# Expert loop of an adaLN transformer block: eight gather buffers instead of four, and GpSimd's loop unrolled with its index columns read where they lie

## The chip, the cores and the metric

The kernel runs on one core of a Trainium2 chip. A core has five engines that run their own instruction streams and meet on semaphores: TensorE (PE in the profile; its weight loads are PEld), VectorE (DVE), ScalarE (ACT), GpSimd (POOL) and SyncE (SP), which here only issues transfers. SBUF is the memory on the core, PSUM holds TensorE's results, DRAM is outside. The metric is the device time of one execution in microseconds (us), lower is better.

## The reference

One block of a diffusion transformer over 4 batches of 1024 tokens of width 512. What matters here is its second half, a mixture of 64 experts with six choices per token:

```python
h = _layernorm(x) * (1 + cb) + sb
x = x + gb * (y + shared)                   # y: routed experts, summed per token
# E, K, H, F = 64, 6, 512, 192 ; CAP = 96 rows per expert
buf = zeros((E, CAP + 1, H)).at[se, slot].set(h[tok])[:, :CAP]
hid = silu(einsum('ech,ehf->ecf', buf, w_gate)) * einsum('ech,ehf->ecf', buf, w_up)
out = einsum('ecf,efh->ech', hid, w_down)
y = segment_sum(out[se, pos] * w, tok)
```

For each expert 96 token rows are gathered, sent through gate, up and down products, weighted, and added to the rows of the output.

## The kernel before, in words

Attention, norms, the router and the shared expert run batch by batch in a loop over four batches. They end at about 1600 us, with `idu`, a table in SBUF of 96 x 64 token indices, one column per expert. After that comes the expert loop, to which the change is confined. The work of an expert e is spread over all engines, each with its own hand-written order, and every buffer's reuse is a semaphore wait:

- **SP** loads the expert's weights from DRAM into one of four buffers: 768 KB for gate and up (`weg`), 384 KB for down (`wed`).
- **POOL** issues two indirect transfers. `gather` (L767) brings the 96 rows of `htab` that the index column names into `gath`; `scatter` (L777) adds the 96 weighted rows `ye` to the output. Before each, the index column is copied out of `idu` into a small tile of its own (`idg` L764, `ids` L771), and POOL waits for that copy. The scatter of e waits for the semaphore `ye` (its rows are ready) and for `sc` (the scatter of e - 1 has landed). The gather that reuses a buffer waits for `ye` of the expert that used it last.
- **PE**, in this order for expert e: `gate_up(e)` (L1433, 12 matmuls), `turn_x(e + 1)` (L1646, four transposes of `gath`; waits for that gather), `down(e - 1)` (L1662), a small product for the gate of the residual (L1667), `turn_h(e)` (L1674).
- **ACT** copies the turned rows (`gt`, L878), rounds the weights (`wgs`, L898), takes the tanh (L904) and two copies out of PSUM (`gbs` L885, `hte` L891).
- **DVE**, in this order: one-hot column (L1353), `gated(e)` (L1359, L1362), `rows_low(e + 1)` (L1377), `weighted(e - 1)` (L1370), which makes `ye` in one of two buffers, and `weights_low(e + 2)` (L1382), which subtracts the rounded weights from the weights: two inputs in SBUF, 128 x 1536 elements. `weighted(e)` waits for the down product, for `gbs`, and for `sc`, that is until the scatter of e - 2 has landed and its `ye` buffer is free.

In POOL's loop the gather of expert n + 4 stands ahead of the scatter of n + 1, that is right behind the scatter of n.

Of the kernel before, what the change touches and what calls it, by code (L numbers as in the profile page):

```python
# [11 lines left out]
U32 = mybir.dt.uint32  # L12

P = 128
B, S, D = 4, 1024, 512
# [8 lines left out]
E, TOPK, F = 64, 6, 192  # L24
# [63 lines left out]
def beside(n):  # L88
# [140 lines left out]
    "ic": "index column for the gather",  # L229
# [18 lines left out]
    "is": "index column for the sum",  # L248
# [3 lines left out]
def build(nc, x, wqkvo, bq, bk, bv, bo, gate_w, bias, w_gu, w_dn, ws_gu, ws_dn, c_t, wmod, out):  # L252
# [10 lines left out]
    with ctx:  # L263
# [4 lines left out]
        def at(name, off, shape, dt=F32):  # L268
            return nc.alloc_sbuf_tensor_at(name, shape, dt, offset=base + off)
# [120 lines left out]
        NW = 4  # L390
        weg = [at(f"weg{n}", 6 * KiB * n, [P, KT, 2 * F]) for n in range(NW)]
        wed = [at(f"wed{n}", 24 * KiB + 4 * KiB * n, [FH + 1, 2, D]) for n in range(NW)]
        gath = [at(f"gath{n}", 48 * KiB + 2304 * n, [CAP, HW]) for n in range(NW)]
# [9 lines left out]
        idg = [at(f"idg{n}", 78 * KiB + 32 * n, [CAP, 1], U32) for n in range(NW)]  # L403
        ids = [at(f"ids{n}", 78 * KiB + 32 * NW + 32 * n, [CAP, 1], U32) for n in range(NW)]
# [20 lines left out]
        s_we, s_wd, s_ga = ([s[f"{x}{n}"] for n in range(4)] for x in ("we", "wd", "ga"))  # L425
# [242 lines left out]
        def _(pool):  # L668
# [91 lines left out]
            def gather(e, r, reused):  # L760

                if reused:
                    pool.wait_ge(s["ye"], e - (NW - 1))
                pool.tensor_copy(idg[r][:, :], idu[:, bass.ds(e, 1)]).then_inc(s["ic"], 1)  # L764
                pool.wait_ge(s["ic"], e + 1)
                pool.sem_inc(s["pas"], 1)
                pool.indirect_dma_start(gath[r][:, :], None, htab, bass.IndirectOffsetOnAxis(ap=idg[r][:, :], axis=0)).then_inc(  # L767
                    s_ga[r], 16)

            def scatter(e, r, first):  # L770
                pool.tensor_copy(ids[r][:, :], idu[:, bass.ds(e, 1)]).then_inc(s["is"], 1)  # L771
                pool.wait_ge(s["is"], e + 1)
                pool.wait_ge(s["ye"], e + 1)
                if not first:
                    pool.wait_ge(s["sc"], e * 16)
                pool.sem_inc(s["pas"], 1)
                pool.indirect_dma_start(out, bass.IndirectOffsetOnAxis(ap=ids[r][:, :], axis=0), ye[r % 2][:, :], None,  # L777
                                        compute_op=ALU.add).then_inc(s["sc"], 16)
# [6 lines left out]
            for e in range(NW):  # L785
                gather(e, e, False)
            scatter(0, 0, True)

            with pool.Fori(0, (E - NW) // NW) as k:
                for r in range(NW):  # L790
                    gather(k * NW + (r + 4), r, True)
                    scatter(k * NW + (r + 1), (r + 1) % NW, False)
            for e in range(E - NW + 1, E):
                scatter(e, e % NW, False)
# [144 lines left out]
        def _(dve):  # L939
# [425 lines left out]
            def weighted(e, r, early):  # L1365
                dve.wait_ge(s["dne"], e + 1)
                dve.wait_ge(s["gbs"], e + 1)
                if not early:
                    dve.wait_ge(s["sc"], (e - 1) * 16)
                dve.scalar_tensor_tensor(out=ye[r % 2][:, :], in0=pC[0:CAP, r % 2, :], scalar=gath[r % 4][:, bass.ds(e + D, 1)],  # L1370
                                         in1=gbs[r % 2][:, :], op0=ALU.mult, op1=ALU.mult).then_inc(s["ye"], 1)
# [23 lines left out]
            with dve.Fori(0, (E - NW) // NW - 1) as k:  # L1395
                for r in range(NW):
                    e = k * NW + (r + 3)
                    ohcopy(e, r + 3, False)
                    gated(e, r + 3, False)
                    rows_low(k * NW + (r + 4), r + 4)  # L1400
                    weighted(k * NW + (r + 2), r + 2, False)
                    weights_low(k * NW + (r + 5), r + 5)
            for e in range(E - NW - 1, E):
                ohcopy(e, e, False)
                gated(e, e, False)
                if e + 1 < E:
                    rows_low(e + 1, e + 1)
                weighted(e - 1, e - 1, False)
                if e + 2 < E:
                    weights_low(e + 2, e + 2)  # L1410
# [4 lines left out]
        def _(pe):  # L1415
# [227 lines left out]
            def turn_x(e, r, uses):  # L1643
                pe.wait_ge(s_ga[r % 4], uses)
                for k in range(KT):
                    last = pe.transpose(pB[:, r % 2, k * CAP:(k + 1) * CAP], gath[r % 4][:, k * P:k * P + P],  # L1646
                                        ident[0:CAP, 0:CAP])
                last.then_inc(s["xte"], 1)
# [37 lines left out]
            with pe.Fori(0, (E - NW) // NW) as k:  # L1686
                for r in range(NW):
                    e = k * NW + (r + 3)
                    gate_up(e, r + 3)
                    turn_x(k * NW + (r + 4), r + 4, k * 16 + 16 * ((r + 4) // 4 + 1))  # L1690
                    down(k * NW + (r + 2), r + 2, False, k * 16 + 16 * ((r + 2) // 4 + 1))
                    turn_h(e, r + 3, False)
# [48 lines left out]
```

## Time and profile before

| | |
|---|---|
| median of 3 runs | 2136.38 us (2132.69 to 2136.63) |
| profiled execution, first to last instruction | 2135.2 us; 1.2 us under the median |
| expert loop, first to last scatter | 1630.13 to 2124.12 us |
| PE busy | 1743.3 us (82%) |
| DVE busy | 1357.5 us (64%) |
| ACT busy | 753.2 us (35%) |
| POOL busy | 483.0 us (23%) |
| DMA | 299.57 MB, mean 140 GB/s |

The profile is one execution taken by the hardware profiler, and the file of times has the runs, not this execution's own time beside its span. Busy shares are means over the attention stage and the expert loop together, which have different limits. The expert loop is read from its own stretch.

### The profile page before, as it was taken

Reading aid. Unit: us, or ns where it says so; the run is one execution under the profiler, and the core shown is the slowest. Engines: PE = TensorE matmul, PEld = TensorE weight load, DVE = VectorE, ACT = ScalarE, POOL = GpSimd, SP = SyncE. Lnnn points to the kernel's source line nnn. Section 1 sums busy time; section 2 is a strip of 40 time slices with the busy share of each in tenths; the row PEclk is TensorE's granted clock in tenths of the full one; section 3 lists DMA queues with packets and bytes.
Section 4 is the critical chain, followed back from the end, with each engine's and each line's share of the span. In section 5 each row is a group of like instructions: output and inputs, shape, how many; then the busy total and the mean of one; then the engine's idle time right before and its main releaser. Section 6 shows DMA issues by size and latency. Waiting matters only on the chain. (4 is left out here: it accounts for less than half of the span.)

```text
span 2135.2 us, 28747 instructions
## 1 busy us (share of the span) xinstructions
PE 1743.3 (82%) x9301; PEld 1055.7 (49%) x9301; DVE 1357.5 (64%) x3430; ACT 753.2 (35%) x1440; POOL 483.0 (23%) x476
## 2 busy tenths in 40 slices
PE   4399998879999987999998789998806777777875
PEld 0275444667544566744456674445604444444443
DVE  3556877755687875668787566878684444454443
ACT  2314554231455323145531314552103333343332
POOL 2000102410001331000133000013303444444443
PEclk9699999899999998999999999999957878798777
DMA  8684213148322214833321573421135777787774
GB/s 353 261 220 128 61 71 110 65 169 213 105 61 108 87 49 184 213 90 81 112 78 45 195 202 81 121 75 75 59 102 144 200 194 194 199 215 209 202 188 94
DMA packets 105408, 299.57 MB, mean 140 GB/s; under 512 B 23591, under 2 KB 24243, under 8 KB 99223
## 3 DMA queue, kind: packets, MB, share of 16 engines
q1 hardware_dynamic: 94012, 271.17, 40.4%
q0 software_dynamic: 11264, 26.75, 7.0%
q8 instruction: 71, 1.16, 0.2%
q14 instruction: 61, 0.49, 0.1%
HBM read 221.85 MB, written 75.47 MB: 139 GB/s over the span
## 5 line engine op out<-in xcount | busy, mean ns | idle before, releaser
L1141 DVE CUSTOM_DVE_ANT_0 pD<-pD,mask 128x512 f32<-128x512 f32 (+3 forms) x512 | 284.5, 577 | 86.6 <-PE pD L1479 83.5
L847 ACT ACTIVATE p_buf<-pA 128x512 f32<-128x512 f32 (+3 forms) x512 | 242.4, 498 | 225.9 <-PE pA L1499 137.9
L722 POOL TENSOR_TENSOR od<-od,tmp 128x512 f32<-128x512 f32 x32 | 41.1, 1283 | 902.0 <-DVE tmp L1172 902.0
L1495 PE MATMUL pA<-q_stk,k_stk 97*128 97x512 f32 (+3 forms) x512 | 199.1, 413 | 1.6 <-ACT p_buf L847 1.6
L1479 PE MATMUL pD<-k_stk,q_stk 97*128 97x512 f32 (+3 forms) x512 | 189.3, 389 | 2.8 <-DVE mx L1141 2.3
L1433 PE MATMUL pA<-wgs,gt 128*96 128x384 f32 x768 | 173.2, 382 | 9.7 <-DVE gt L1377 9.7
L1141 DVE CUSTOM_DVE_ANT_0 pB<-pB,mask 128x512 f32<-128x512 f32 (+3 forms) x256 | 149.3, 583 | 47.9 <-PE pB L1479 46.0
L777 POOL DMA_INDIRECT out<-ye,ids x64 | 117.9, 1842 | 245.7 <-DVE ye L1370 200.8
L1513 PE MATMUL pC<-p_buf,v_rows 128*32 128x512 f32 (+3 forms) x1536 | 166.6, 506 | 2.0 <-ACT od L475 2.0
L1513 PE MATMUL pC<-p_buf,ones 128*32 128x512 f32 (+3 forms) x1536 | 164.8, 501 | 0.0
L847 ACT ACTIVATE p_buf<-pB 128x512 f32<-128x512 f32 (+3 forms) x256 | 124.2, 485 | 100.7 <-PE pB L1499 96.9
L1495 PEld LDWEIGHTS pA<-q_stk,k_stk 97*128 97x128 f32 x512 | 100.0, 198 | 114.8 <-ACT p_buf L847 96.1
L1662 PE MATMUL pC<-wed,hte 97*96 97x512 f32 x256 | 154.0, 733 | 0.6 <-ACT hte L891 0.6
L1433 PEld LDWEIGHTS pA<-wgs,gt 128*96 128x96 f32 x768 | 138.5, 188 | 23.0 <-DVE gt L1377 10.2
L1646 PE MATMUL pB<-ident,gath 96*128 96x96 f32 x256 | 42.4, 301 | 122.1 <-DMA gath<-htab,idg 122.1
L1370 DVE SCALAR_TENSOR_TENSOR ye<-pC,gath,gbs 96x512 f32<-96x512 f32 x64 | 47.8, 747 | 142.8 <-ACT gbs L885 112.2
L1479 PEld LDWEIGHTS pD<-k_stk,q_stk 97*128 97x128 f32 x512 | 97.2, 195 | 69.2 <-DVE mx L1141 47.6
L1382 DVE TENSOR_TENSOR wgs<-weg,wgs 128x1536 fp32r<-128x1536 f32 x64 | 111.7, 1745 | 13.8 <-DMA oh<-ohb 11.6
L1479 PE MATMUL pB<-k_stk,q_stk 97*128 97x512 f32 (+3 forms) x256 | 99.8, 390 | 19.6 <-DMA k_stk<-scr_row 15.3
L1141 DVE DVE_READ_ACCUMULATOR2_ANT mx<- 128x1 f32 x768 | 108.6, 141 | 0.0
L898 ACT ACTIVATE wgs<-weg 128x1536 fp32r<-128x1536 f32 x64 | 94.4, 1475 | 36.1 <-DMA weg<-in_w_gu 36.1
L1495 PE MATMUL pB<-q_stk,k_stk 97*128 97x512 f32 (+3 forms) x256 | 103.2, 403 | 0.0
(229 smaller groups left out, 3367.8 us busy)
## 6 DMA issues: line engine op xcount, KB each, us to landing
weg<-in_w_gu SPq DMA_DIRECT2D x64, 768.0 KB, 6.1
q_stk<-scr_qk SPq DMA_DIRECT2D x48, 512.0 KB
k_stk<-scr_qk SPq DMA_DIRECT2D x48, 512.0 KB
wed<-in_w_dn SPq DMA_DIRECT2D x64, 384.0 KB, 4.4
scr_qk<-hi_s SPq DMA_DIRECT2D x64, 256.0 KB, 2.1
scr_qk<-lo_s SPq DMA_DIRECT2D x64, 256.0 KB, 2.3
x_rows<-in_x SPq DMA_DIRECT2D x10, 1024.0 KB, 8.1
wq<-scr_w SPq DMA_DIRECT2D x10, 1024.0 KB, 6.4
```

The lines of the kernel that those rows point to most:

```text
L777: pool.indirect_dma_start(out, bass.IndirectOffsetOnAxis(ap=ids[r][:, :], axis=0), ye[r % 2][:, :], None, compute_op=ALU.add).then_inc(s[" ...
L847: act.activation(p_buf[:, st % 2, j, q0:CH], score_bank[v % 3][:, q0:CH], ACT.Exp).then_inc(s["ex"], 1)
L898: act.activation(wgs[0][r % 2][:, :, :], weg[r % 4][:, :, :], ACT.Copy).then_inc(s["wgh"], 1)
L1141: dve.tensor_tensor_reduce(unit_bank[n % 3][:, 0:w], unit_bank[n % 3][:, 0:w], mask[:, x0:x0 + w], 1.0, -3e38, ALU.add, ALU.max, mx[:, j, ...
L1370: dve.scalar_tensor_tensor(out=ye[r % 2][:, :], in0=pC[0:CAP, r % 2, :], scalar=gath[r % 4][:, bass.ds(e + D, 1)], in1=gbs[r % 2][:, :], o ...
L1382: dve.tensor_tensor(wgs[1][r % 2][:, :, :], weg[r % 4][:, :, :], wgs[0][r % 2][:, :, :].bitcast(F32), ALU.subtract).then_inc(s["wgl"], 1)
L1433: last = pe.matmul(dst, lhs(a, k), rhs(b, k), start=t == 0, stop=t == len(terms) - 1)
L1479: pe.matmul(unit_bank[n % 3][:, 0:w], q_stk[g % 3][0:STK, j, i * P:i * P + P], k_stk[g % 3][0:STK, j, kc * CH:kc * CH + w], start=True, st ...
L1495: last = pe.matmul(score_bank[v % 3][:, q0:CH], k_stk[g % 3][0:STK, j, kt * P:kt * P + P], q_stk[g % 3][0:STK, j, c * CH + q0:(c + 1) * CH ...
L1513: last = pe.matmul(pC[j * DH:(j + 1) * DH, bank, q0:CH], lhs, p_buf[:, st % 2, j, q0:CH], start=first, stop=final, skip_group_check=True)
L1646: last = pe.transpose(pB[:, r % 2, k * CAP:(k + 1) * CAP], gath[r % 4][:, k * P:k * P + P], ident[0:CAP, 0:CAP])
L1662: last = pe.matmul(pC[0:CAP, r % 2, :], hte[r % 2][:, k, :], wed[r % 4][:, k, :], start=k == 0, stop=k == 1)
```

## The change

Eight buffers `gath` (at another place in SBUF) take the place of four, each with its own semaphore, so that a gather waits for the expert eight places back. The two index tiles and their copies go: the transfers read the column `idu[:, e:e+1]` in place. POOL's loop is written out for all 64 experts, in the order scatter(e), gather(e + 8). The loops of DVE and PE, which must name the buffer, turn over eight experts in place of four; what they do for an expert, and in which order, stays.

```diff
@@ buffers and semaphores
-        gath = [at(f"gath{n}", 48 * KiB + 2304 * n, [CAP, HW]) for n in range(NW)]
+        gath = [at(f"gath{n}", 145 * KiB + 2304 * n, [CAP, HW]) for n in range(NGA)]
-        idg = [at(f"idg{n}", 78 * KiB + 32 * n, [CAP, 1], U32) for n in range(NW)]
-        ids = [at(f"ids{n}", 78 * KiB + 32 * NW + 32 * n, [CAP, 1], U32) for n in range(NW)]
+        s_ga = [s[f"ga{n}"] for n in range(NGA)]
@@ GpSimd
-            def gather(e, r, reused):
-
-                if reused:
-                    pool.wait_ge(s["ye"], e - (NW - 1))
-                pool.tensor_copy(idg[r][:, :], idu[:, bass.ds(e, 1)]).then_inc(s["ic"], 1)
-                pool.wait_ge(s["ic"], e + 1)
+            def gather(e):
+
+                if e >= NGA:
+                    pool.wait_ge(s["ye"], e - (NGA - 1))
                 pool.sem_inc(s["pas"], 1)
-                pool.indirect_dma_start(gath[r][:, :], None, htab, bass.IndirectOffsetOnAxis(ap=idg[r][:, :], axis=0)).then_inc(
-                    s_ga[r], 16)
-
-            def scatter(e, r, first):
-                pool.tensor_copy(ids[r][:, :], idu[:, bass.ds(e, 1)]).then_inc(s["is"], 1)
-                pool.wait_ge(s["is"], e + 1)
+                pool.indirect_dma_start(gath[e % NGA][:, :], None, htab,
+                                        bass.IndirectOffsetOnAxis(ap=idu[:, e:e + 1], axis=0)).then_inc(s_ga[e % NGA], 16)
+
+            def scatter(e):
                 pool.wait_ge(s["ye"], e + 1)
-                if not first:
+                if e:
                     pool.wait_ge(s["sc"], e * 16)
                 pool.sem_inc(s["pas"], 1)
-                pool.indirect_dma_start(out, bass.IndirectOffsetOnAxis(ap=ids[r][:, :], axis=0), ye[r % 2][:, :], None,
+                pool.indirect_dma_start(out, bass.IndirectOffsetOnAxis(ap=idu[:, e:e + 1], axis=0), ye[e % 2][:, :], None,
                                         compute_op=ALU.add).then_inc(s["sc"], 16)
...
-            for e in range(NW):
-                gather(e, e, False)
-            scatter(0, 0, True)
-
-            with pool.Fori(0, (E - NW) // NW) as k:
-                for r in range(NW):
-                    gather(k * NW + (r + 4), r, True)
-                    scatter(k * NW + (r + 1), (r + 1) % NW, False)
-            for e in range(E - NW + 1, E):
-                scatter(e, e % NW, False)
+            for e in range(NGA):
+                gather(e)
+            for e in range(E):
+                scatter(e)
+                if e + NGA < E:
+                    gather(e + NGA)
@@ VectorE and TensorE: the same body, eight experts to a turn (NGA = 8)
-            with dve.Fori(0, (E - NW) // NW - 1) as k:
-                for r in range(NW):
+            with dve.Fori(0, (E - NGA) // NGA) as k:
+                for r in range(NGA):
...
-            with pe.Fori(0, (E - NW) // NW) as k:
-                for r in range(NW):
-                    e = k * NW + (r + 3)
-                    gate_up(e, r + 3)
-                    turn_x(k * NW + (r + 4), r + 4, k * 16 + 16 * ((r + 4) // 4 + 1))
-                    down(k * NW + (r + 2), r + 2, False, k * 16 + 16 * ((r + 2) // 4 + 1))
-                    turn_h(e, r + 3, False)
+            with pe.Fori(0, (E - NGA) // NGA) as k:
+                for r in range(3, NGA + 3):
+                    both(k * NGA + r, r, k)
```

POOL's instructions at the start of the expert loop, before. `s_idt` tells that `idu` is there, `s_ic` and `s_is` that an index copy is done; waits stand in brackets.

```order
L764 COPY idg_193<-idu 96x1 [waits s_idt,s_w_last]
L767 DMA gath_169<-htab,idg_193 96x576 [waits s_ic]
L764 COPY idg_194<-idu 96x1
L767 DMA gath_170<-htab,idg_194 96x576 [waits s_ic]
L764 COPY idg_195<-idu 96x1
L767 DMA gath_171<-htab,idg_195 96x576 [waits s_ic]
L764 COPY idg_196<-idu 96x1
L767 DMA gath_172<-htab,idg_196 96x576 [waits s_ic]
L771 COPY ids_197<-idu 96x1
L777 DMA out<-ye_191,ids_197 4192x512 [waits s_is,s_ye]
```

The same place of the changed kernel, up to its second scatter.

```order
L767 DMA gath_169<-htab,idu 96x576 [waits s_w_last,s_idt]
L767 DMA gath_170<-htab,idu 96x576
L767 DMA gath_171<-htab,idu 96x576
L767 DMA gath_172<-htab,idu 96x576
L767 DMA gath_173<-htab,idu 96x576
L767 DMA gath_174<-htab,idu 96x576
L767 DMA gath_175<-htab,idu 96x576
L767 DMA gath_176<-htab,idu 96x576
L775 DMA out<-ye_195,idu 4192x512 [waits s_ye]
L767 DMA gath_169<-htab,idu 96x576 [waits s_ye]
L775 DMA out<-ye_196,idu 4192x512 [waits s_ye,s_sc]
```

Four gathers and four index copies stood ahead of the first scatter; now eight gathers and no copy do, and from there scatter and gather take turns.

POOL's instructions in the middle of the loop before, from one gather to the next (ISA is an instruction on a semaphore, REGISTER_ALU the arithmetic for a wait's value).

```order
L764 ISA [waits s_ye]
L764 COPY idg_193<-idu 96x1
L765 REGISTER_ALU
L767 DMA gath_169<-htab,idg_193 96x576 [waits s_ic]
L771 ISA
L771 COPY ids_198<-idu 96x1
L772 REGISTER_ALU
L775 REGISTER_ALU [waits s_ye,s_is]
L777 DMA out<-ye_192,ids_198 4192x512 [waits s_sc]
```

The same of the changed kernel, two experts of it.

```order
L775 DMA out<-ye_195,idu 4192x512 [waits s_ye,s_sc]
L767 DMA gath_171<-htab,idu 96x576 [waits s_ye]
L775 DMA out<-ye_196,idu 4192x512 [waits s_ye,s_sc]
L767 DMA gath_172<-htab,idu 96x576 [waits s_ye]
L775 DMA out<-ye_195,idu 4192x512 [waits s_ye,s_sc]
```

Both copies and the register arithmetic are gone; the scatter's wait for `sc` stays in its place. On DVE one expert of the changed loop reads as follows, from the one-hot column to `weights_low` of the expert two places on.

```order
L1347 COPY ohc_198<-oh 12x96
L1353 SCALAR_TENSOR_TENSOR hae_188<-the_186,pA 96x192 [waits s_hte,s_the]
L1356 SCALAR_TENSOR_TENSOR hhe_190<-hae_188,pA 96x192 [waits s_ech]
L1368 REGISTER_ALU
L1371 TENSOR_TENSOR gt_0_179<-pB,gt_0_177 128x384 [waits s_gue,s_gte]
L1363 ISA [waits s_gbs,s_dne]
L1364 ISA [waits s_sc]
L1364 SCALAR_TENSOR_TENSOR ye_195<-pC,gath_171,gbs_193 96x512
L1375 REGISTER_ALU
L1376 TENSOR_TENSOR wgs_1_184<-weg_162,wgs_1_182 128x1536 [waits s_wgh]
```

Nothing moved on DVE except that the loop's turn is longer; `ye` still waits for `s_sc`, and `weights_low` still stands right behind it.

## Rows read from the trace of the kernel before

**Rows 1.** The profile's page: span, and the shares of the chain that ended last.
```profile
span 2135.2 us, 28747 instructions
DMA gath<-htab,idg 7%; PE pC L1662 4%; PE pC L1513 4%; PE pA L1433 2%; POOL out L777 2%; DMA out<-ye,ids 2%; PE pC L1433 1%; PE pA L1495 1%; PE pD L1479 1%; PE pB L1646 1%; DVE ye L1370 1%; PE pB L1495 1%; DMA k_stk<-scr_row 1%; PE pD L1667 1%; ACT gbs L885 1%
```

**Rows 2.** Who waited, 1640 to 2128 us: total us, times, longest.
```profile
PE pB L1646 <- DMA gath<-htab,idg: 111.3, 32, 6.1
```

**Rows 3.** Chain that ended last, in order of time: start us, us, what.
```profile
1611.25 2.72 DMA oh<-ohb
...
2064.05 4.69 DMA out<-ye,ids
2070.64 4.93 DMA out<-ye,ids
2077.33 4.82 DMA out<-ye,ids
...
2108.45 4.60 DMA out<-ye,ids
2113.98 4.20 DMA out<-ye,ids
...
2124.12 1.42 POOL out L777
```

**Rows 4.** Timeline of POOL: start us, us, instruction, idle before and releaser.
```profile
2067.09 0.95 POOL L767 DMA_INDIRECT gath<-htab,idg  x1 [0.84 <-POOL idg L764]
...
2113.98 1.45 POOL L777 DMA_INDIRECT out<-ye,ids  x1 [3.33 <-DMA out<-ye,ids]
```

**Rows 5.** Timeline of PE in three stretches of the loop.
```profile
1739.40 3.62 PE L1662 MATMUL pC<-wed,hte 97*96 97x512 f32 x4
...
2072.03 0.55 PE L1646 MATMUL pB<-ident,gath 96*128 96x96 f32 x4 [1.67 <-DMA gath<-htab,idg]
2072.42 1.88 PE L1662 MATMUL pC<-wed,hte 97*96 97x512 f32 x4
```

**Rows 6.** Timeline of DVE in the same turn.
```profile
2075.59 0.75 DVE L1370 SCALAR_TENSOR_TENSOR ye<-pC,gath,gbs 96x512 f32<-96x512 f32 x1 [1.88 <-DMA out<-ye,ids]
2076.25 1.74 DVE L1382 TENSOR_TENSOR wgs<-weg,wgs 128x1536 fp32r<-128x1536 f32 x1
```

**Rows 7.** Timeline of PE, first experts, before any scatter.
```profile
1622.24 2.33 PE L1433 MATMUL pA<-wgs,gt 128*96 128x384 f32 x12 [0.25 <-DVE gt L1377]
...
1627.05 2.31 PE L1433 MATMUL pA<-wgs,gt 128*96 128x384 f32 x12
```

**Rows 8.** Timelines of DVE and POOL at 2025 us.
```profile
2024.72 1.74 DVE L1382 TENSOR_TENSOR wgs<-weg,wgs 128x1536 fp32r<-128x1536 f32 x1
...
2025.14 2.15 POOL L767 DMA_INDIRECT gath<-htab,idg  x1 [2.02 <-DVE ye L1370]
```

**Rows 9.** Tile `out`, 1640 to 2128 us: ns min/median/max, landing; then tile `gath`.
```profile
L777 POOL DMA_INDIRECT out<-ye,ids x62: 1423/1991/1999, 1646.8 to 2124.1; - x62
DMA to landing us min/median/max: 4.1/4.8/7.7
...
DMA to landing us min/median/max: 3.1/4.4/7.6
```

**Rows 10.** Stretches: busy us and (instructions) by engine, granted clock, DMA share, GB/s.
```profile
1740.00:1840.00 100.00, 76.51 (x295) 45.19 (x293) 47.44 (x78) 38.45 (x65) 43.96 (x51) 0.82 0.74 202
2064.00:2091.00 27.00, 21.38 (x98) 13.01 (x96) 15.87 (x28) 12.33 (x21) 14.58 (x17) 0.97 0.89 234
```

**Rows 11.** Timeline of POOL and DVE, start of the expert loop.
```profile
1606.09 0.95 POOL L767 DMA_INDIRECT gath<-htab,idg  x1 [0.83 <-POOL idg L764]
...
1613.99 1.76 DVE L1382 TENSOR_TENSOR wgs<-weg,wgs 128x1536 fp32r<-128x1536 f32 x1 [11.65 <-DMA oh<-ohb]
...
1628.52 0.74 DVE L1370 SCALAR_TENSOR_TENSOR ye<-pC,gath,gbs 96x512 f32<-96x512 f32 x1
...
1630.13 1.51 POOL L777 DMA_INDIRECT out<-ye,ids  x1 [20.92 <-DVE ye L1370]
```

More of the change, by code:

```diff
@@ L228 @@
     "ga3": "",
-    "ic": "index column for the gather",
+    "ga4": "",
+    "ga5": "",
+    "ga6": "",
+    "ga7": "",
     "pas": "passes of GpSimd",
@@ L247 @@
     "sc": "rows added to the output",
-    "is": "index column for the sum",
 }
@@ L390, in build @@
         NW = 4
+        NGA = 8
         weg = [at(f"weg{n}", 6 * KiB * n, [P, KT, 2 * F]) for n in range(NW)]
         wed = [at(f"wed{n}", 24 * KiB + 4 * KiB * n, [FH + 1, 2, D]) for n in range(NW)]
-        gath = [at(f"gath{n}", 48 * KiB + 2304 * n, [CAP, HW]) for n in range(NW)]
+        gath = [at(f"gath{n}", 145 * KiB + 2304 * n, [CAP, HW]) for n in range(NGA)]
         gt = [[at(f"gt{n}_{m}", (58, 118)[n] * KiB + 1536 * m, [P, KT, CAP], F32R) for m in range(2)] for n in range(2)]
@@ L424, in build @@
         s_xi, s_hw, s_pw = [s["xi0"], s["xi1"]], [s["hw0"], s["hw1"]], [s[f"pw{n}"] for n in range(4)]
-        s_we, s_wd, s_ga = ([s[f"{x}{n}"] for n in range(4)] for x in ("we", "wd", "ga"))
+        s_we, s_wd = ([s[f"{x}{n}"] for n in range(NW)] for x in ("we", "wd"))
+        s_ga = [s[f"ga{n}"] for n in range(NGA)]
         s_wst, s_wwr = [s["wst0"], s["wst1"]], [s["wwr0"], s["wwr1"]]
@@ L1369, in weighted @@
                     dve.wait_ge(s["sc"], (e - 1) * 16)
-                dve.scalar_tensor_tensor(out=ye[r % 2][:, :], in0=pC[0:CAP, r % 2, :], scalar=gath[r % 4][:, bass.ds(e + D, 1)],
+                dve.scalar_tensor_tensor(out=ye[r % 2][:, :], in0=pC[0:CAP, r % 2, :], scalar=gath[r % NGA][:, bass.ds(e + D, 1)],
                                          in1=gbs[r % 2][:, :], op0=ALU.mult, op1=ALU.mult).then_inc(s["ye"], 1)
@@ L1394, in _ @@
                     weighted(e - 1, e - 1, True)
-            with dve.Fori(0, (E - NW) // NW - 1) as k:
-                for r in range(NW):
-                    e = k * NW + (r + 3)
+            with dve.Fori(0, (E - NGA) // NGA) as k:
+                for r in range(NGA):
+                    e = k * NGA + (r + 3)
                     ohcopy(e, r + 3, False)
                     gated(e, r + 3, False)
[L1400 to L1403, printed above, removed]
+                    rows_low(k * NGA + (r + 4), r + 4)
+                    weighted(k * NGA + (r + 2), r + 2, False)
+                    weights_low(k * NGA + (r + 5), r + 5)
+            for e in range(E - NGA + 3, E):
                 ohcopy(e, e, False)
@@ L1643, in turn_x @@
             def turn_x(e, r, uses):
-                pe.wait_ge(s_ga[r % 4], uses)
+                pe.wait_ge(s_ga[r % NGA], uses)
                 for k in range(KT):
-                    last = pe.transpose(pB[:, r % 2, k * CAP:(k + 1) * CAP], gath[r % 4][:, k * P:k * P + P],
+                    last = pe.transpose(pB[:, r % 2, k * CAP:(k + 1) * CAP], gath[r % NGA][:, k * P:k * P + P],
                                         ident[0:CAP, 0:CAP])
@@ L1685, in _, with both @@
                 turn_h(e, e, e == 0)
-            with pe.Fori(0, (E - NW) // NW) as k:
-                for r in range(NW):
-                    e = k * NW + (r + 3)
-                    gate_up(e, r + 3)
-                    turn_x(k * NW + (r + 4), r + 4, k * 16 + 16 * ((r + 4) // 4 + 1))
-                    down(k * NW + (r + 2), r + 2, False, k * 16 + 16 * ((r + 2) // 4 + 1))
-                    turn_h(e, r + 3, False)
+            def both(e, r, k):
+                gate_up(e, r)
+                turn_x(e + 1, r + 1, k * 16 + 16 * ((r + 1) // NGA + 1))
+                down(e - 1, r - 1, False, k * 32 + 16 * ((r - 1) // NW + 1))
+                turn_h(e, r, False)
+            with pe.Fori(0, (E - NGA) // NGA) as k:
+                for r in range(3, NGA + 3):
+                    both(k * NGA + r, r, k)
+            for e in range(E - NGA + 3, E - 1):
+                both(e, e, 0)
             gate_up(E - 1, E - 1)
```

## The prediction, on record before the result

> **What bounds the kernel now.** I read the page first: the chain that ended last has the gather as its largest single entry, 7% of a span of 2135.2 us [rows 1]. The table of waits says who pays: PE stood 111.3 us before the transposes of `turn_x`, 32 times, up to 6.1 us [rows 2]. The chain in order of time and the timelines of three engines then give one turn of the loop that makes these waits. The scatter of an expert starts at 2064.05 [rows 3], the gather behind it on POOL at 2067.09 [rows 4], 3.04 later. PE gets the rows at 2072.03 [rows 5], 4.94 later. In PE's order `down` of the expert two places back stands behind that transpose, so its `ye` follows at 2075.59 [rows 6], and its scatter, on which the next gather but one hangs, at 2077.33 [rows 3], 1.74 after `ye` began. That is 13.28 us for two experts, 6.64 for one. Where the gather lands late (up to 7.6 us, [rows 9]) the turn is longer still, and there is a second price: after a wait of that kind the granted clock is at the lower of its two levels (1.2 in place of 2.4 GHz). Two `down` products took 3.62 us at 1739.40 and 1.88 at 2072.42 [rows 5]; over 1740 to 1840 us the mean granted clock was 0.82, over the steadier stretch from 2064 it was 0.97 [rows 10].
>
> From the first scatter at 1630.13 [rows 11] to the last at 2124.12 [rows 3] there are 493.99 us and 63 intervals: 7.84 us for an expert. All of the change lies in this stretch; I work out the new interval and multiply.
>
> **The change part by part.** *Eight buffers.* The gather of e + 8 now stands behind the scatter of e, so the turn above runs over six experts in place of two: 13.28 / 6 = 2.2 us each, and with the slowest gather, 2.7 more, still under 2.7 us each. No other bound is as low, so the gather leaves the path. PE's waits for it go to nothing, and with them the long pauses after which the clock stood at its lower level.
>
> *What is late next.* I see three candidates.
>
> First, the engines themselves. Before any scatter was out, two `gate_up` follow each other at 1622.24 and 1627.05 [rows 7]: 4.8 us an expert at the upper clock, with nothing waited for but the engines' own results.
>
> Second, the chain of scatters, because each waits for the one before to land. At the tail, where weights no longer stream, landing takes 4.20 us from the start of the instruction (2113.98), and the next one starts about 0.9 later: 2108.45 + 4.60 = 2113.05, start at 2113.98 [rows 3]. POOL's instruction took 1.45 us of it [rows 4]. That is 5.1 us. Beside streaming weights landing took 4.69, 4.93 and 4.82 where the tail's scatter of the same kind (2108.45, released by `ye`) took 4.60 [rows 3]; I add the mean difference, 0.2. So 5.3 us for a scatter that nothing holds up: more than the engines' 4.8. The engines therefore run ahead of the scatters until DVE's `weighted` has to wait for `sc`, the landing of the scatter two places back.
>
> Third, a lock-step that follows from this. Once DVE waits for `sc`, the landing that starts scatter n + 1 on POOL also starts `ye` of n + 2 on DVE. DVE reacts at once: a transfer that started at 1611.25 landed 2.72 later [rows 3], and DVE began at 1613.99 [rows 11], 0.02 after. `weights_low` begins 0.66 after `ye` begins and lasts 1.74 [rows 6], so it holds DVE from about 0.7 to 2.45 after the landing, with a tenth for the sequencer's steps between. POOL's scatter starts at 0.9, inside it. The trace shows what then happens to a POOL transfer: the gather of 2025.14 began 0.42 after a `weights_low` that ended at 2026.46, and took 2.15 us against 0.95 for one alone [rows 8, 4]; it ended 0.83 after `weights_low` did. Of 1.32 us of overlap it lost 1.20. The scatter's overlap here is about 1.6, so I charge 1.45.
>
> The Trainium skill, "SBUF — State Buffer", section on the two sides and their ports, speaks against this change: of a VectorE instruction with two SBUF inputs and a GpSimd one that reads SBUF, whoever starts first has the shared ports for the whole instruction and the other stands still. The gather row agrees; no row of before shows a scatter that starts under a whole `weights_low`. By the rule the scatter loses all its overlap; without it the interval would be the 5.3 above.
>
> The interval is then 0.9 + 4.2 + 0.2 + 1.45 = 6.75 us. Its bounds: nothing of the 1.45 lost, 5.3; or a landing as late as the worst seen, 7.7 [rows 9], and 0.9: 8.6. I take 6.75, because the landings of the stretch whose pace is nearest (6.64) lie close together, 4.69 to 4.93.
>
> *Index copies gone.* A gather on POOL stood 0.84 behind its copy [rows 4]. All of this now lies under the landing of the scatter: POOL needs 0.9 + 1.45 for a scatter and about 0.9 + 0.95 for a gather, 4.2 us of 6.75 (5.65 with the 1.45 lost). I cost it at nothing; were the landing shorter than that, POOL would be the bound at 4.2 to 5.65.
>
> *The start.* Eight gathers at about 1.8 us (0.83 + 0.95 [rows 11]) take some 14 us from 1601, up to about 1616. DVE's first expert waits until 1613.99 for something else, and the first scatter is due at 1630.13 [rows 11]. Nothing.
>
> *Longer programs.* POOL runs straight on; the turns of DVE and PE are twice as long and half as many. PE has 6.75 - 4.8 = 1.95 us to spare per expert, DVE more; I cost it at nothing, and at up to 2 us for each of seven turns if a jump back should stall.
>
> *Clock and transfers.* At 6.6 us an expert the clock was 0.97 and the transfers' share 0.89 [rows 10]. Both carry over to 6.75.
>
> **The sum.** The lock does not hold from the start. `ye` of expert 0 is at 1628.52 and its scatter at 1630.13 [rows 11]; that lands 4.78 later, which I estimate from landings of 4.6 to 4.9 [rows 3], at 1634.9. `ye` of expert 2, at the engines' pace, is due at 1638.1: 3.2 us of lead, which 5.3 - 4.8 = 0.5 per expert eats in six or seven. So 8 intervals of 5.3 = 42.4; 53 of 6.75 = 357.8; the last 2 have no `weights_low` beside them, at 5.1 = 10.2. Together 410.4 against 493.99: 83.6 us less. The profiled execution goes from 2135.2 to 2051.6; the median of the runs stands 1.2 above it: **2053 us**.
>
> **The rivals.**
>
> *No lock.* POOL's scatter might get in before `weights_low`: it starts about 0.2 us after it by my count, which a few more sequencer steps on DVE would undo. The interval would be 5.3 by the chain, but the transfers then bind: a share of 0.89 at 6.6 us an expert [rows 10] is 5.9 us of transfers per expert. 63 x 5.9 = 372, 122 less: about 2014 us; if packets pack closer when more are waiting, 5.5 and 1990. For it: a scatter released by a landing took 1.45 in the tail [rows 4]. Against it: DVE had no `weights_low` left there.
>
> *The scatters crowd out.* Slower than before: gathers, weights and the scatter's own rows share the transfer engines, and with gathers far ahead nothing spaces them. The scatter's landing is the chain, so its landing alone decides: with 0.9 ahead of it, every landing over 6.94 us makes the interval longer than 7.84. With 7.1 to 7.2 throughout the interval is 8.05 and the time 13 us more, 2150 us. For it: single landings up to 7.7, the lock already takes mine to 5.85. Against: the median of 62 was 4.8 [rows 9]. Halfway, an interval of 7.4, gives about 2110.
>
> *The scatter is short.* A fit in the Trainium skill ("DMA: Bandwidth & Descriptors", on the anatomy of a SWDGE transfer) would have such a transfer done in 2.0 us plus its bytes over 436e3 per us, an estimate of 2.5 us. No scatter landed under 4.1 [rows 9]. Were scatters to land that soon, the engines' own pace of 4.8 us [rows 7] would bind: 63 x 4.8 = 302, 192 less, 1945 us. The shortest landing seen and the 5.9 us of transfers both speak against it.
>
> *It doesn't do what it says.* If a gather behind a scatter on POOL still came too late, the time would stay at 2136. The lead of six experts leaves no room for that.
>
> **How the numbers follow.** A difference of 0.2% (4 us) is about what a measurement of this kernel can tell from no change. Lock-step: 0.55, with 2038 to 2080 as its own range (intervals of 6.5 to 7.2 over 53 experts). No lock: 0.27. Crowded but faster, 7.3 to 7.7: 0.08. Slower: 0.06. Short scatters and no effect: 0.02 each. The range reaches from the closer-packed end of no lock to somewhat past the lock's own: 1988 to 2090, which leaves out about 0.17. Faster 0.91, same 0.03, slower 0.06.
>
> **What would show it.** In the changed profile PE's wait for `gath` is near zero and the clock near 1.0 from about 1630. DVE's `ye` waits for `out`, over 2 us at a time, some fifty times. The scatter's instruction is about 2.9 us long instead of 1.99, its landing 5.8, and scatters start 6.7 to 6.8 apart. The prediction is wrong if the scatter stays at 1.5 to 2.0 us (then the transfers' share should be near its top, or the engines fully busy), or if its landing passes 6.9.

## The result and the profile after

The changed kernel takes 2130.08 us (median of 17 runs, 2119.87 to 2138.93), the kernel before 2136.52 (17 runs, 2130.75 to 2144.19): a ratio of 0.9965 [0.9949, 0.998]. That is 0.35% faster. The forecast was 2053 us, with a range of 1988 to 2090, so the result lies outside the range.

The page of the changed kernel: span, shares of the chain that ended last, and two groups (line, operation, count | busy us, mean ns | idle before, what ended most of it).

```profile
span 2132.8 us, 28196 instructions
...
DMA out<-ye,idu 13%; PE pC L1507 4%; PE pC L1427 2%; PE pA L1489 1%; PE pD L1473 1%; PE pA L1427 1%; PE pB L1489 1%; DMA k_stk<-scr_row 1%; PE pB L1473 1%; DMA scr_qk<-lo_s 1%; DVE lb L990 0%; DVE keys L992 0%; PE pD L1427 0%; DVE h2b L1270 0%; DVE x_rows L1252 0%
...
L775 POOL DMA_INDIRECT out<-ye,idu x64 | 182.9, 2858 | 253.9 <-issue 188.2
L1364 DVE SCALAR_TENSOR_TENSOR ye<-pC,gath,gbs 96x512 f32<-96x512 f32 x64 | 47.8, 747 | 255.7 <-DMA out<-ye,idu 242.9
```

Who waited from 1640 to 2128 us (us in total, times, longest).

```profile
DVE ye L1364 <- DMA out<-ye,idu: 242.9, 59, 8.2
...
PE pD L1668 <- DVE hhe L1356: 105.7, 43, 6.6
```

The gather has left the chain [rows 1] and PE's wait for it has left the table [rows 2]. The landing of the scatter has taken its place: 13% of the span, and `ye` on DVE waits for it 59 times. PE now waits as long as it did, 105.7 against 111.3 us [rows 2], but for DVE, which stands before `ye`. With long waits left, the clock rose little: 0.85 from 1740 to 1840 us, where it was 0.82 [rows 10].

The scatters of the changed kernel (ns min/median/max; first and last start), and their landing.

```profile
L775 POOL DMA_INDIRECT out<-ye,idu x64: 1403/3034/3047, 1638.9 to 2121.4; - x64
...
DMA to landing us min/median/max: 4.1/6.8/11.0
```

The instruction went from 1.99 to 3.03 us and the landing from 4.8 to 6.8 [rows 9]. From the first scatter at 1638.85 to the last at 2121.44 there are 63 intervals of 7.66 us, against 7.84 before and 6.75 forecast. In what follows a scatter is called held, or locked, when it stands still beside `weights_low`, and the two loads of one expert's weights (1.2 MB) are called a burst. One turn in the timeline shows the lock-step, and what was not forecast (start us, us, instruction, idle before and releaser; SPq is SP's issue of a load).

```profile
1763.20 0.75 DVE L1364 SCALAR_TENSOR_TENSOR ye<-pC,gath,gbs 96x512 f32<-96x512 f32 x1 [3.77 <-DMA out<-ye,idu]
...
1763.42 1.88 PE L1656 MATMUL pC<-wed,hte 97*96 97x512 f32 x4
...
1763.87 1.74 DVE L1376 TENSOR_TENSOR wgs<-weg,wgs 128x1536 fp32r<-128x1536 f32 x1
1763.90 3.03 POOL L775 DMA_INDIRECT out<-ye,idu  x1 [3.11 <-issue]
...
1765.47 0.33 SPq L469 DMA_DIRECT2D wed<-in_w_dn  x1
...
1766.00 0.33 SPq L464 DMA_DIRECT2D weg<-in_w_gu  x1
...
1767.23 0.93 POOL L767 DMA_INDIRECT gath<-htab,idu  x1 [0.30 <-issue]
...
1772.17 0.75 DVE L1364 SCALAR_TENSOR_TENSOR ye<-pC,gath,gbs 96x512 f32<-96x512 f32 x1 [5.35 <-DMA out<-ye,idu]
...
1772.85 3.04 POOL L775 DMA_INDIRECT out<-ye,idu  x1 [4.69 <-issue]
```

One landing starts `ye` and, 0.7 us later, `weights_low` (L1376) and the scatter side by side; the scatter is held to 3.03 us. But SP sends for the next weights at 1765.47 and 1766.00, before the scatter's instruction is through at 1766.93. What lets these loads go is not `weights_low`, which ends at 1765.61, after the first of them, but a `down` product of PE, which frees a `wed` buffer (L1656; it ends at 1765.30). The load of gate and up follows the first load by 0.53. Over the loop it is the same (what SP waited for, 1640 to 2128 us):

```profile
SPq L469 <- PE pC L1656: 381.7, 59, 12.6
```

The transfers by queue in the two stretches that follow (packets, MB, share of the 16 engines):

```profile
q1 hardware_dynamic: 205, 1.01, 99.5%
```

That is 1766.9 to 1769.9: the weights have the engines, and no row of the software queue, on which the scatter's rows travel, stands in the answer. From 1769.9 to 1772.0:

```profile
q0 software_dynamic: 175, 0.42, 78.4%
q1 hardware_dynamic: 31, 0.09, 11.3%
```

Only now do the rows move, those of the scatter and of the gather behind it. The scatter of 1763.90 lands 8.1 us after its start. At the tail, where no weights are left, a locked scatter shows what the lock costs alone (timeline of POOL):

```profile
2100.04 3.04 POOL L775 DMA_INDIRECT out<-ye,idu  x1 [5.24 <-DMA out<-ye,idu]
2106.64 1.40 POOL L775 DMA_INDIRECT out<-ye,idu  x1 [3.56 <-DMA out<-ye,idu]
2111.58 1.40 POOL L775 DMA_INDIRECT out<-ye,idu  x1 [3.53 <-DMA out<-ye,idu]
...
2121.44 1.40 POOL L775 DMA_INDIRECT out<-ye,idu  x1 [3.52 <-DMA out<-ye,idu]
```

Starts 6.60 apart behind the locked one, 4.94 behind the free one: 1.66 us for the lock. With 0.79 us from landing to start (0.83 in the middle of the loop) the landings are 5.81 and 4.15. No row moves here until 2108.5 either, 0.5 us after the free instruction is through, so of the 3.0 us without rows in the turn above some 2.5 are the burst's.

Where the burst falls decides what it costs, as the timelines of POOL and SP show for the 57 scatters of 2.7 us or more. Where SP issued no first load from 0.7 us ahead of the scatter's start to 4.5 behind it (16 of them), the next scatter started 6.6 us later in the median. Where it was issued 2.3 to 3.3 us behind the start (12), 7.7 us; where 1.2 to 2.0 us behind it (11), 9.2. The other 18 lie between 6.8 and 10.3.

The start of the loop, in the chain that ended last (start us, us, what):

```profile
1613.77 0.47 SPq L655
...
1615.56 5.55 DMA oh<-ohb
1621.14 1.76 DVE wgs L1376
```

In the same stretch, the timeline of POOL, second gather of eight:

```profile
1607.19 0.93 POOL L767 DMA_INDIRECT gath<-htab,idu  x1 [0.30 <-issue]
```

The small load `oh`, for which DVE's first expert waits, took 5.55 us beside eight gathers against 2.72 before [rows 3], and DVE began at 1621.14 in place of 1613.99 [rows 11].

### The profile page after: what moved, and what is told of

It reads as the page before. It is cut to its first block and busy times, and to the rows that moved or that the text cites. A ratio compares the mean times of both kernels' runs of the same rounds, so it can differ in the third digit from the quotient of the medians.

```text
span 2132.8 us, 28196 instructions
## 1 busy us (share of the span) xinstructions
PE 1737.8 (81%) x9301; PEld 1067.4 (50%) x9301; DVE 1352.8 (63%) x3430; ACT 756.8 (35%) x1440; POOL 502.6 (24%) x348
## 5 line engine op out<-in xcount | busy, mean ns | idle before, releaser
L775 POOL DMA_INDIRECT out<-ye,idu x64 | 182.9, 2858 | 253.9 <-issue 188.2
L1427 PE MATMUL pA<-wgs,gt 128*96 128x384 f32 x768 | 197.2, 421 | 16.4 <-DVE gt L1371 13.4
L1427 PEld LDWEIGHTS pA<-wgs,gt 128*96 128x96 f32 x768 | 155.5, 210 | 45.1 <-DVE gt L1371 28.0
L1656 PE MATMUL pC<-wed,hte 97*96 97x512 f32 x256 | 124.3, 609 | 0.6 <-ACT hte L885 0.6
L1376 DVE TENSOR_TENSOR wgs<-weg,wgs 128x1536 fp32r<-128x1536 f32 x64 | 111.7, 1745 | 16.6 <-DMA oh<-ohb 14.5
L1668 PE MATMUL pD<-ident,hhe 96*96 96x96 f32 x128 | 27.1, 300 | 106.3 <-DVE hhe L1356 106.2
```

Of the source, the lines that this page charges most:

```text
L1376: dve.tensor_tensor(wgs[1][r % 2][:, :, :], weg[r % 4][:, :, :], wgs[0][r % 2][:, :, :].bitcast(F32), ALU.subtract).then_inc(s["wgl"], 1)
L1427: last = pe.matmul(dst, lhs(a, k), rhs(b, k), start=t == 0, stop=t == len(terms) - 1)
L1656: last = pe.matmul(pC[0:CAP, r % 2, :], hte[r % 2][:, k, :], wed[r % 4][:, k, :], start=k == 0, stop=k == 1)
```

## The experiments

Eleven kernels; unless the text says so, each is the changed kernel with one edit. The edits are shown in part, `...` marks what is left out. "Landing" is the median from the start of the scatter's instruction, "interval" the mean of 63.

**Order on DVE.** The landing no longer finds `weights_low` right behind `ye`:

```diff
-                    weighted(k * NGA + (r + 2), r + 2, False)
                     weights_low(k * NGA + (r + 5), r + 5)
+                    weighted(k * NGA + (r + 2), r + 2, False)
... (the same in the last experts, behind the loop)
```

> The changed kernel, with weights_low ahead of weighted on DVE, so that what stands behind ye is no longer the instruction with two SBUF inputs. Theory 1 (the scatter's instruction is held up for 1.6 us by weights_low, and its rows then come behind a burst of weights, 1.1 us on average): the scatter's instruction goes from 3.04 to about 1.45 us, its landing from 7.0 to between 4.4 and 5.3, scatters start 5.3 to 6.1 us apart instead of 7.66, and the time falls to 1985 to 2035 us. Theory 2 (the scatter's rows are slow because all transfers share the same engines, and the instruction's length is hidden under that): the landing moves by less than 0.5 us, the interval stays over 7.1, the time over 2095 us.

Measured: 2066.14 us (4 runs, 2061.93 to 2068.49), 0.9666 [0.9627, 0.9704] of the kernel before. Its scatters:

```profile
L775 POOL DMA_INDIRECT out<-ye,idu x63: 1403/1436/1461, 1640.8 to 2055.3; - x63
...
DMA to landing us min/median/max: 3.9/5.5/10.2
```

The lock is gone (1.44 us), interval 6.66. Theory 1 has the direction, and its 1985 to 2035 is missed: landings still run from 3.9 to 10.2 us, though nothing holds the scatter up. (`weights_low` now stands beside the gather, whose instruction takes 2.06 us in the median in place of 0.93.)

**Weights.** The loop loads only a sliver of each expert's weights from the fifth expert on (the products are then those of the wrong weights); first with DVE's order as changed, then with the order of the experiment above too.

```diff
-            sp.dma_start(weg[r][:, :, :], w_gu[...]...)
+            n, f = (1, 8) if reused else (KT, 2 * F)
+            sp.dma_start(weg[r][:, 0:n, 0:f], w_gu[...]...[:, 0:n, 0:f])
```

(and `wed` in the same way)

> The changed kernel, with only 4 KB and 3 KB loaded of each expert's weights from the fifth expert on (the first four are loaded whole and used again), so nearly all streaming of weights is gone and the experts are computed with the wrong weights. Theory 1: the scatter's instruction stays at 3.04 us, because weights_low still runs over it; without the burst its rows land 2.75 us later, landing 5.8, interval 6.65, time about 2070 us. Theory 2: the landing falls to about 4.2 and the interval to the engines' pace, 4.8 to 5.1 us, time under 1975 us.

> Both edits together: weights_low ahead of weighted, and only 4 KB and 3 KB loaded of each expert's weights from the fifth on (wrong weights). Both theories: the bare chain of scatters, instruction 1.45, landing 4.2, interval 5.0 to 5.2 us, time 1965 to 1980 us. What it tells is whether the two costs add up: from 7.66 the two single runs should take away about 1.6 + 1.0, and leave 5.1.

Measured: 2021.24 us and 1961.12 us, one run each. The scatters of the first from 1760 to 2000 us:

```profile
L777 POOL DMA_INDIRECT out<-ye,idu x38: 1403/3033/3048, 1758.0 to 1998.3; - x38
...
DMA to landing us min/median/max: 3.9/5.7/7.1
```

and of the second over the loop:

```profile
L777 POOL DMA_INDIRECT out<-ye,idu x63: 1403/1437/3012, 1638.6 to 1948.1; - x63
...
DMA to landing us min/median/max: 3.8/4.1/5.6
```

In the first the scatters ran free until about the twentieth (4.9 apart), then the lock held, with a landing of 5.7 where the prediction had 5.8 and an interval of about 6.5; the late lock is why the 2070 expected was missed. Without both the interval is 4.99, between the engines' 4.8 and the free chain's 5.1 [rows 3, 7]. The four corners: 7.66 with lock and weights, 6.66 without the lock, about 6.5 without weights, 4.99 without either. Each costs 1.0 to 1.2 us beside the other and 1.5 to 1.7 alone.

**The change in parts.** Four buffers with the rest kept; eight buffers with the index copies kept; DVE's order in the kernel before.

```diff
-        NGA = 8
+        NGA, NB = 8, 4
-                if e >= NGA:
-                    pool.wait_ge(s["ye"], e - (NGA - 1))
+                if e >= NB:
+                    pool.wait_ge(s["ye"], e - (NB - 1))
```

> The changed kernel with four gather buffers instead of eight: POOL written out and the index columns read in place remain. Theory 1 (the eight buffers moved the bound from the gather's turn to the chain of scatters, and only that made DVE wait for landings): with four buffers the gather's turn binds again, 1.2 us shorter per turn of two experts because the copy is gone; DVE's ye waits for gbs, the scatter's instruction is 2.0 us, interval about 7.2, time 2090 to 2115 us, faster than with eight buffers. Rival: the loss has nothing to do with how far ahead the gathers are; then the scatter's instruction is 3.04 us here too and the time is that of eight buffers, 2125 to 2135 us.

Measured: 2132.9 us (12 runs), 0.9984 [0.9963, 1.0005]; instruction 2.10, landing 4.9, interval 7.85. Its waits:

```profile
PE pB L1640 <- DMA gath<-htab,idu: 109.4, 26, 6.1
```

Theory 1's 2090 to 2115 is missed: columns read in place and a written-out loop give nothing that can be told from no change, and PE waits for the gather as before [rows 2]. The rival's time came in, but not its instruction of 3.04 us, so it doesn't hold either.

```diff
+                pool.tensor_copy(idg[e % 4][:, :], idu[:, e:e + 1]).then_inc(s["ic"], 1)
+                pool.wait_ge(s["ic"], e + 1)
...
+                pool.tensor_copy(ids[e % 4][:, :], idu[:, e:e + 1]).then_inc(s["is"], 1)
+                pool.wait_ge(s["is"], e + 1)
```

> The other half of the change: eight gather buffers and POOL written out, but the index columns copied into tiles of their own ahead of each transfer, as before. Theory 1 (the eight buffers alone make the chain of scatters the bound and bring the lock; copies are hidden under the landing): scatter's instruction 3.0 us, interval 7.5 to 8.0, time 2120 to 2150 us, within 1% of the changed kernel. Rival (reading the columns in place is what lengthens the scatter's instruction): instruction 1.5 to 2.0 us, landing under 5.5, time under 2080 us.

Measured: 2130.99 us (10 runs), 0.9973 [0.9948, 0.9999]; instruction 2.95, interval 7.69. Eight buffers alone bring the lock, and with it the whole result.

```diff
-                    weighted(k * NW + (r + 2), r + 2, False)
                     weights_low(k * NW + (r + 5), r + 5)
+                    weighted(k * NW + (r + 2), r + 2, False)
```

> The kernel before (four gather buffers, index copies) with weights_low ahead of weighted on DVE. Theory 1 (before, the turn through the gather binds, and ye stands on it, so the order on DVE gives little there): scatter's instruction 1.45 instead of 2.0, but ye comes later by what weights_low takes beyond DVE's wait for gbs; time 2110 to 2150 us. Rival (the order on DVE alone holds the gain and the eight buffers give nothing): time under 2085 us, as e1_low_first.

Measured: 2146.39 us (10 runs), 1.0032 [1.0013, 1.0051]; instruction 1.45, landing 4.2, interval 7.96. The order by itself gains nothing while the gather binds: with the eight buffers there it takes off 64 us (2130.08 to 2066.14).

**More `ye` buffers.** Four in place of two, and DVE's loop written out for it, so that `ye` waits for a landing two scatters earlier.

```diff
-                    dve.wait_ge(s["sc"], (e - 1) * 16)
+                    dve.wait_ge(s["sc"], (e - 3) * 16)
```

> The changed kernel with four ye buffers instead of two (and DVE's loop written out), so that weighted waits for the scatter four places back. Theory 1 (the lock comes from the chain of scatters being slower than the engines, not from the number of buffers): DVE gets ahead by two experts more and is then released by landings as before; instruction 3.0 us over most of the loop, time 2110 to 2135 us, at most 20 us under the changed kernel from a later start of the lock. Rival (two ye buffers tie DVE to the scatters): with four, the instruction falls to 1.5 to 2.0 us and the time under 2090 us.

Measured: 2127.42 us (10 runs), 0.9944 [0.9924, 0.9964]; instruction 3.02, landing 6.4, interval 7.65. The chain of landings sets the pace with four buffers as with two.

**When the weights come.** Here SP's loads also wait for the landing of an earlier scatter, which comes last of their waits, so the burst falls at one place in each turn. The down weights of e now go out with the gate and up weights of e + 2, where they were those of e + 1. DVE's order is first as changed, then with `weights_low` ahead.

```diff
-            with sp.Fori(0, (E - NW) // NW - 1) as k:
...
+            load_gate_up(sp, NW + 1, 1, True)
+            for e in range(NW, E):
+                if e >= 6:
+                    sp.wait_ge(s["sc"], 16 * (e - 5))
+                load_down(sp, e, e % NW, True)
+                if e + 2 < E:
+                    load_gate_up(sp, e + 2, (e + 2) % NW, True)
```

> The changed kernel with only the pacing of the weight loads, DVE's order as it was. Theory 1: the lock stays, instruction 3.0 us; the rows come after the burst, landing 5.7 to 6.0, interval 6.5 to 6.8 as without weights, time 2055 to 2080 us. Rival (capacity): landing stays near 7, time over 2115 us.

Measured: 2069.17 us (4 runs), 0.9673 [0.9644, 0.9702].

```profile
L773 POOL DMA_INDIRECT out<-ye,idu x63: 1403/3034/3045, 1644.5 to 2059.4; - x63
...
DMA to landing us min/median/max: 4.1/5.8/7.5
```

The lock is whole, and the place of the burst was changed: SP issues it 0.81 us ahead of the scatter, and it is over when the late rows are ready. The interval is 6.68, close to the 6.75 forecast for the change itself.

> weights_low ahead of weighted, as in the run e1_low_first, and SP's weight loads let go by a landing: the down weights of expert e and the gate and up weights of e + 2 are issued when the scatter of e - 6 has landed, so the burst has about 3 us before the next scatter's rows are ready. Theory 1 (what is left between e1_low_first's 6.67 us per expert and the bare 4.96 is rows that come behind a burst already under way): landing 4.2 to 5.0, interval 5.1 to 5.9, time 1965 to 2015 us. Rival (the transfers' capacity, not their timing, takes the difference): same bytes, interval stays over 6.3, time over 2045 us.

Measured: 2053.19 us (4 runs), 0.9595 [0.9565, 0.9625]; instruction 1.44, landing 5.6, interval 6.46. The expected 1965 to 2015 is missed: rows of a scatter that nothing holds are ready sooner, and find the same burst still under way. Behind the scatter of 1785.22, whose instruction is through at 1786.66, the weights have the engines alone from 1786.7 to 1788.7 (136 packets, 0.73 MB). So taking the lock away gave 0.2 us here in place of 1.6. The rival's numbers, an interval over 6.3 and a time over 2045 us, came in here and in the next kernel; the last one decides about it.

To get the burst behind the rows, it was then released by POOL's own count (`pas`), whose increment stands behind the scatter in the program, ahead of the next gather:

```diff
-                    sp.wait_ge(s["sc"], 16 * (e - 5))
+                    sp.wait_ge(s["pas"], min(10 + 2 * (e - 5), 64 + e - 3))
```

> As e5_paced_low_first (weights_low ahead of weighted, SP's weight loads paced), but a pair of loads is let go not by a landing but by POOL reaching the gather that follows the next scatter, some 2.3 us later, so that the burst should start about when the scatter's rows do and be over before the next scatter's rows are ready. Theory 1 (what a scatter loses is the rest of a burst that is under way when its rows are ready; in e5_paced_low_first the burst was still under way, as it takes 4.2 us and not 3): landing 4.2 to 5.2, interval 5.1 to 6.0, time 1970 to 2025 us. Rival (capacity of the transfers): interval 6.2 or more, time 2045 us or more.

Measured: 2094.85 us (4 runs), 0.9796 [0.975, 0.9842]; landing 6.4, interval 7.10. Missed, and the timeline of SP and POOL says why:

```profile
1782.62 0.33 SPq L469 DMA_DIRECT2D wed<-in_w_dn  x1
1782.79 1.44 POOL L773 DMA_INDIRECT out<-ye,idu  x1 [3.25 <-issue]
1783.00 0.43 SPq L464 DMA_DIRECT2D weg<-in_w_gu  x1
```

The count ran ahead of the transfer: SP issued 0.17 us before the scatter began. In the kernel released by the landing it had issued 0.82 before (1784.40 against 1785.22). The burst came 0.65 us later, and the landing 0.8. That fits rows that wait for the burst's end.

Last, the loads were released by a step of DVE that follows `ye` (`rows_low` done), some 1.4 us after the scatter's start:

```diff
-                    sp.wait_ge(s["sc"], 16 * (e - 5))
+                    sp.wait_ge(s["gtl"], e)
```

> As e5_paced_low_first, but a pair of weight loads is let go when DVE has finished rows_low, some 2.2 us after a landing and 1.4 us after the next scatter's instruction began (in e10_paced_behind_rows POOL's count ran ahead of its transfers, so the loads went out at the scatter's start and its rows still came behind the burst). Theory 1 (the landing follows the end of the burst): the burst now starts about when the scatter's rows do and is over 0.3 us before the next ones are ready; landing 4.2 to 5.2, interval 5.1 to 6.0, time 1970 to 2025 us. Rival (capacity): interval 6.2 or more, time 2045 us or more.

Measured: 2013.54 us (5 runs, 2007.15 to 2020.55), 0.944 [0.9412, 0.9468], better than both kernels.

```profile
L773 POOL DMA_INDIRECT out<-ye,idu x62: 1403/1437/1930, 1642.6 to 1994.0; - x62
...
DMA to landing us min/median/max: 4.1/4.7/6.9
```

One turn in its transfers by queue, for the scatter of 1804.58 whose loads SP issued at 1805.93 and 1806.31: from 1804.6 to 1806.2, to 1808.9, and to 1811.0.

```profile
q1 hardware_dynamic: 94, 0.52, 85.9%
q0 software_dynamic: 14, 0.06, 10.6%
```

```profile
q0 software_dynamic: 161, 0.35, 85.0%
q1 hardware_dynamic: 54, 0.20, 19.3%
```

```profile
q1 hardware_dynamic: 140, 0.66, 102.6%
q0 software_dynamic: 1, 0.00, 0.1%
```

The old burst ends, the rows go (0.41 MB, those of the gather of 1800.75 first, then the scatter's), the next burst follows. From 1806.4 to 1808.2 the rows have 110 packets and the loads, though issued, 2. This kernel differs from the two before it by one wait of SP, and all move 299.6 MB: 7.10, 6.46 and 5.77 us an expert. So the transfers' capacity, the rival of these three, did not set the pace of the first two. From 1700 to 1900 us (busy us and instructions by engine, clock, DMA share, GB/s):

```profile
1700.00:1900.00 200.00, 181.64 (x808) 112.28 (x807) 128.23 (x210) 107.38 (x178) 118.61 (x70) 0.97 1.00 281
```

The transfers are at their top, at an interval of 5.77, and the clock is 0.97. This is the state that the prediction had as its rival without a lock (5.9 us of transfers per expert, 2014 us); the lock's absence alone did not bring it, as the first experiment's 6.66 shows.

## Why the prediction was wrong

The steps, in their order:

- *The gather leaves the path*: right. No wait of PE for it is left, and the kernel with four buffers has it still.
- *The lock-step*: right in kind, and nearly in size. The instruction was forecast at 2.9 us and is 3.03; `ye` waits for the landing 59 times where some fifty were forecast. The lock costs 1.59 us of instruction (3.03 - 1.44) against 1.45. By the rule of the Trainium skill ("SBUF — State Buffer", on the two sides and their ports) the scatter stands still for its whole overlap; the trace agrees, since 1.59 of an overlap of 1.71 (1763.90 to 1765.61) were lost, and none once `weights_low` stood elsewhere.
- *Streaming weights, 0.2 us of the landing*: **the step that failed**. A locked landing was to take 4.2 + 0.2 + 1.45 = 5.85. Without weights it takes 5.81 (tail) and 5.7 (sliver of weights); with them it takes 6.83 on average (7.66 less the 0.83 from landing to start), and 7.01 over the 57 held scatters alone (7.84 less the same). So the term is 1.0 to 1.2, not 0.2, and it is no constant: from nothing to some 2.6 us, by the place of the burst. I took it from three landings of the kernel before, whose bursts SP had issued some 3 us ahead of the scatter, so that they were over, or all but over, when the rows were ready. The 7.7 among the landings of the whole loop [rows 9] was the sign that it isn't always so. The prediction's own sign, a landing past 6.9, came in many turns: the median is 6.8, the longest 11.0. The load ahead of the scatter of 2070.64, in the timeline of SP before:

```profile
2067.78 0.33 SPq L467 DMA_DIRECT2D wed<-in_w_dn  x1
```

- *Why it is there in most turns*: PE's `down` lets the loads go at a place in the turn that shifts, and the lock makes the rows late. A load issued 1.2 to 2.0 us behind the start of a held scatter is ahead of its rows, and those turns are the longest (9.2); the last kernel above issues it 1.35 behind the start of a scatter that nothing holds, and takes 5.77. The paced kernel keeps the lock and the bytes and gets 6.68, so the timing of the burst, and not the mere presence of the weights, makes the difference.
- *The start, costed at nothing*: wrong. The first scatter starts at 1638.85, 8.7 us later than before. In the profile before, DVE's wait for `oh` ended 13.85 us after `idu` was there (1600.14), after the change 16.68 (1604.46), so the eight gathers, which stand 0.30 apart and not the 0.83 that the prediction took from behind an index copy, cost 2.8 us there (with four buffers it is 13.25). The 4.3 by which `idu` itself came later lie ahead of the expert loop, where no code was changed: in the kernels above with eight buffers and whole weights it came anywhere from 1595.93 to 1605.29, so a difference of that size needs no cause in the change. The rest follows `oh`: one more `gate_up` at the lower clock took 3.9 us where it was 2.33 [rows 7].
- *Eight free intervals at the start*: there was one (5.66). The second took 9.18 behind a scatter that nothing held, and from the third on the lock was there. It took twenty scatters where no weights streamed.
- *Clock near 1.0*: wrong; it is 0.85 from 1740 to 1840 us, with turns of 6.2 to 11.8 us once the lock is there, and waits of PE up to 6.6 over the loop. In the paced kernel, whose turns are even and where PE waits at most 2.7 us from 1700 to 1900, it is 0.96 in the same stretch. So the clock went with the term that failed.
- *Index copies and longer programs, nothing*: right; columns in place and the written-out loop gave 0.9984 [0.9963, 1.0005].

In numbers: the 63 intervals take 482.59 us where 410.4 were forecast, 72.2 more, and the start 8.7: together the 81 us between a span of 2132.8 and the 2051.6 of the sum. (The profiled execution took 2134.6 us, 4.5 over the median; the 4.3 ahead of the loop are of that size.) The nearest rival was "the scatters crowd out", with 7.3 to 7.7 as its milder form. It named the right transfer for another reason, gathers and weights that fill the engines; but their share was 0.72 from 1740 to 1840 us, no higher than before [rows 10]. The transfers were not short of room, they came in the wrong order.

One thing stays open. Whether the rows' descriptors (the entries that tell the transfer engines what to move) lie ready and are passed over, or are themselves written late while the weights stream, these runs don't tell; both give the same landing.

## What to carry to other kernels

When a wait is removed, ask of the next chain not only what its steps cost but what else the same event releases: here one landing starts the scatter and the operation that holds it up, and a product of another engine lets go the load that overtakes it. A transfer that others queue behind is worth releasing by hand, at the point of the turn where it does no harm: with the same bytes and the same work, moving one wait of SP made 7.10 into 5.77 us an expert. And read the worst landing of a transfer as a state that a change may make the rule.

## What the runs showed of the hardware

- In these turns what is under way goes first. From 1766.9 to 1769.9 a burst on the hardware queue had 99.5% of the transfer engines while no row of the software queue moved, though the scatter's instruction was through. In the last kernel it was the other way round: loads issued at 1805.93 and 1806.31 had 2 packets from 1806.4 to 1808.2, while the rows had 110. It is no rule for every stretch: in the first experiment's kernel both queues moved side by side from 1862.5 to 1865.0 (0.37 and 0.39 MB). The Trainium skill ("DMA: Bandwidth & Descriptors", on queues, rings and completion order) has each engine take turns, packet by packet, between the queues it has work for; by that, rows that lay ready would have moved in the first stretch. None did; whether they lay ready is the open point above.
- A semaphore count that POOL raises between its transfers is no sign that the one before it has begun: what it released came 0.17 us before the scatter began, though the increment stands behind that scatter in the program.
- POOL's next indirect transfer starts 0.30 us after the last when the index column is read in place, and started 0.84 behind an index copy [rows 4].
- A scatter held by `weights_low` for 1.6 us delays its landing by as much: 5.81 against 4.15 at the tail.
